# A vision-transformer tower on 8 cores: x loads of images 2 to 7 issued by ScalarE instead of SyncE

### What does this kernel compute?

```python
def reference(x, cls_tok, ...):                      # x: 64 x 12 x 224 x 224, float32
    pooled = x.reshape(64, 12, 14, 16, 14, 16).sum(axis=(3, 5))   # sum each 16x16 patch
    h = einsum('bcij,ce->bije', pooled, channel_weights)          # 196 tokens of width 192
    h = concatenate([cls_tok, h])                                 # 197 tokens
    h = h + attention1(layernorm(h))      # 12 heads, causal, w_attn, b_attn, w_proj, b_proj
    h = h + attention2(layernorm(h))      # 12 heads; qkv = x Wqkv + top-2-of-8 low-rank experts (A, Bm)
    return h
```

### What was edited?

The x loads of images 2 to 7 leave SyncE's program. ScalarE issues each of them ahead of the first of its own operations that is planned at least 150 after the load's number in the plan, with the same wait for the buffer. The loads of images 0 and 1, the weights, the copies of the pieces and the stores stay with SyncE.

```diff
+FROM_ACT = 2
+
+
+def issues_of(n):
+
+    start = -1 if n == 0 else PLAN[ORDER["act"][n - 1][0]][ORDER["act"][n - 1][1]]
+    step, i = ORDER["act"][n]
+    return [(image, t) for image in range(FROM_ACT, N_IMAGES) for t in range(3)
+            if start < PLAN[f"load{t}"][image] + 150 <= PLAN[step][i]]
+
...
                     t = int(step[4])
-                    last = XT * i + t - X_TILES
-                    if last >= 0:
-                        sp.wait_ge(dve_done, at(last // XT, f"pooling{last % XT}"))
-                    sp.dma_start(x_buffer(i, t)[:], x_tile(i, t)).then_inc(x_landed(i, t)[0], 16)
+                    if i < FROM_ACT:
+                        sp.dma_start(x_buffer(i, t)[:], x_tile(i, t)).then_inc(x_landed(i, t)[0], 16)
...
-            for step, i in ORDER["act"]:
+            for n, (step, i) in enumerate(ORDER["act"]):
+                for image, t in issues_of(n):
+                    last = XT * image + t - X_TILES
+                    act.wait_ge(dve_done, at(last // XT, f"pooling{last % XT}"))
+                    act.dma_start(x_buffer(image, t)[:], x_tile(image, t)).then_inc(x_landed(image, t)[0], 16)
```

### Where does the old version spend its time?

How to read it: one execution, slowest core, us unless ns; L and a number is a source line. 1 busy time by engine, 2 the same in 40 slices (tenths; PEclk the granted TensorE clock), 3 DMA queues, 4 the chain that set the end, 5 groups by cost and what they waited for, 6 DMA issues and landing times.

```text
span 362.5 us, 7736 instructions; the slowest of 8 cores (353.7 to 362.5 us)
## 1 busy us (share of the span) xinstructions
PE 297.5 (82%) x3003; PEld 225.4 (62%) x3003; DVE 215.1 (59%) x446; ACT 177.5 (49%) x377; POOL 99.7 (28%) x119
## 2 busy tenths in 40 slices
PE   0778979797897767987999989878899986987774
PEld 0444755566775757765577866746579974856552
DVE  6574425779689942466664887325877536554723
ACT  1822263543653273476476530465867442395650
POOL 6114357998898810100000020100000021010000
PEclk9955578999999995998599998995999997798999
DMA  8899899775564070340000071150000065533010
GB/s 156 184 263 200 208 266 246 200 189 148 170 167 75 33 114 6 74 95 1 2 3 19 2 138 31 36 118 1 3 2 19 17 124 96 100 93 44 2 35 17
DMA packets 24398, 33.50 MB, mean 92 GB/s; under 512 B 9748, under 2 KB 21481, under 8 KB 24362
## 3 DMA queue, kind: packets, MB, share of 16 engines
q1 hardware_dynamic: 24362, 33.01, 40.5%
HBM read 28.15 MB, written 4.84 MB: 91 GB/s over the span
## 4 chain that ended last, share of the span: by engine, by line
PE 48%; ACT 11%; issue 11%; POOL 11%; DMA 8%; DVE 5%; SPq 4%; POOLq 0%; DVEq 0%; ACTq 0%
PE banks L1053 5%; POOL xs L762 5%; DMA kept<-pieces 4%; ACT p L1287 4%; PE banks L838 4%; SPq L641 4%; PE banks L851 4%; DMA stack<-kept 4%; PE banks L1100 4%; PE banks L863 3%; PE banks L825 3%; PE banks L847 3%; POOL xs L768 2%; PE banks L1088 2%; PE banks L859 2%
## 5 line engine op out<-in xcount | busy, mean ns | idle before, releaser
L1491 DVE TENSOR_REDUCE mx<-banks 128x4 f32<-128x788 f32 (+1 forms) x48 | 45.0, 970 | 28.6 <-PE banks L838 28.5
L1388 DVE TENSOR_REDUCE mxn<-banks 128x6 f32<-128x768 f32 (+2 forms) x48 | 38.2, 827 | 27.8 <-PE banks L851 27.7
L1287 ACT ACTIVATE p<-banks 128x788 f32<-128x788 f32 (+1 forms) x48 | 37.3, 822 | 14.1 <-PE banks L825 13.8
L762 POOL TENSOR_TENSOR xs<-xs 112x896 f32<-112x896 f32 x18 | 38.3, 2128 | 3.0 <-DMA xs<-in_x_dram 3.0
L838 PE MATMUL banks<-stack 96*128 96x197 bf16 (+1 forms) x192 | 27.4, 292 | 13.0 <-DMA stack<-kept 11.3
L1212 ACT ACTIVATE p<-banks 69x414 f32<-69x414 f32 (+2 forms) x48 | 26.7, 611 | 16.8 <-PE banks L863 16.6
L785 POOL TENSOR_TENSOR rstd<-rstd,minus_half 128x2 f32<-128x2 f32 x8 | 6.0, 751 | 101.0 <-DVE rstd L1430 101.0
L838 PEld LDWEIGHTS banks<-stack 96*128 96x128 bf16 (+1 forms) x192 | 19.9, 123 | 18.8 <-issue 13.3
L805 PE MATMUL banks<-ident_b 128*128 128x512 bf16 x57 | 18.5, 447 | 15.0 <-DVEq L1323 10.4
L825 PE MATMUL banks<-stack 104*128 104x197 bf16 (+1 forms) x192 | 25.6, 278 | 4.5 <-ACT p L1287 2.2
L1369 DVE TENSOR_REDUCE part<-xs 112x14 f32<-112x448 f32 (+1 forms) x24 | 22.8, 961 | 7.8 <-DMA xs<-in_x_dram 3.9
(11 more groups left out here) (211 smaller groups left out, 648.2 us busy)
## 6 DMA issues: line engine op xcount, KB each, us to landing
xs<-in_x_dram SPq DMA_DIRECT2D x24, 784.0 KB, 8.6
stack<-kept SPq DMA_DIRECT2D x64, 73.9 KB, 3.8
kept<-pieces SPq DMA_DIRECT2D x24, 147.8 KB, 3.2
stack<-kept SPq DMA_DIRECT2D x16, 147.8 KB, 4.1
out_dram<-y SPq DMA_DIRECT2D x8, 96.0 KB
p<-in_L_ffn_Wqkv_dram SPq DMA_DIRECT2D x1, 432.0 KB
out_dram<-y SPq DMA_DIRECT2D x8, 51.8 KB
p<-in_L_attn_w_attn_dram SPq DMA_DIRECT2D x1, 288.0 KB
```

What stands on the lines that cost most here:

```text
L762: pool.tensor_tensor(x_rows[:, 0:XF // 2], x_rows[:, 0:XF // 2], x_rows[:, XF // 2:XF], ALU.add).then_inc(pool_done, 1)
L1287: act.activation(probs[0:rows, 4 * (n % 3):4 * (n % 3) + 4, :], tiles(f"st2_{n}", i, rows)[:, :, 0:T], ACT.Exp, scale=SC2).then_inc(act_do ...
L1388: dve.tensor_reduce(dst, scores, AX.X, ALU.max, negate=True).then_inc(dve_done, 1)
L1491: dve.tensor_reduce(mx[0:rows, n // 3, 4 * (n % 3):4 * (n % 3) + 4], tiles(f"mx2_{n}", i, rows)[:, :, 0:T], AX.X, ALU.max).then_inc(dve_do ...
```

### What were the times without the change?

| | |
|---|---|
| time, median of 5 runs | 367.17 us (364.05 to 369.71) |
| profiled execution, own time | 364.25 us |
| span of its slowest core | 362.5 us (cores: 353.7 to 362.5) |
| TensorE busy | 297.5 us (82%) |
| VectorE busy | 215.1 us (59%) |
| ScalarE busy | 177.5 us (49%) |
| GpSimd busy | 99.7 us (28%), nearly all before 125 us |
| chain that ended last | PE 48%, ACT 11%, issue 11%, POOL 11%, DMA 8%, DVE 5%, SPq 4% |
| x loads | 24 of 784 KB, median 8.6 us from issue to landing |

### What did the forecast say?

It took the DMA engines as full from about 15 to 62 us and GpSimd as busy 38.4 of 42 us from 62 to 104 us. Sum: 367.2 + 1 + 2.3 - 1 = 369.5 us, range 361.5 to 376.

### What happened to the run time?

New time over old: 1.040, so slower.

With the x loads of images 2 to 7 on ScalarE the kernel took 379.9 us (median of 6 runs, 376.98 to 383.03) against 365.56 us of the kernel before, run beside it (median of 10). The ratio is 1.040, with a 95% interval of 1.033 to 1.047: about 14 us slower. In some runs the cores of one die show a lower granted clock and the time is some per cent longer; ratios leave such runs out, and two of the four runs with images 4 to 7 alone on ScalarE (377.3 and 378.2 us) were of this kind.

The account below looks back on a forecast made before the run.

Parts of the forecast that it names:

- The bytes put ahead: About 15 to 62 us, DMA engines full: 1.57 MB of x enter before weights and image 1 are through, taking 6.9 us.
- The share on the path: Weights must be turned before image 1's squares, so a third of the 6.9 us, 2.3 us, was put on the path.
- ScalarE's own cost: 18 added issues on ScalarE of about 0.42 us, 7.6 us in all; by its 11% chain share about 1 us lost.
- The worse case: ScalarE blocked several microseconds by an issue on full queues, giving about 375 us; slower by over 1% had chance 0.37.
- The gain from earlier x tiles: Loads of images 2 and 3 no longer behind SyncE's weights: 0 to -1 us, since little waits for them.
- The rival by which GpSimd starts earlier: x tiles landing some 10 us sooner move the GpSimd-bound stretch forward about 6 us: 361 us; faster by over 1% 0.21.

### Why was the prediction wrong?

It gave 369.5 us with a range of 361.5 to 376, and the kernel took 379.9 us. The sum forecast a loss of 0.6%, and the loss was 4.0%. The direction and the mechanism that it named (x bytes put ahead of the weights in full DMA engines) were right. The size of that one term was not: 2.3 us on the path, where about 12 us were found.

The main cause of the loss: five x tiles of images 2 and 3, which used to wait behind the weights, now pass them on a second queue while the DMA engines are full. From 21 to 36 us SyncE's queue moved 226 GB/s before; after, it moved 129 and ScalarE's queue 133. The last weights are issued at 51.8 instead of 37.2 us (medians of eight cores), TensorE can turn them only then, and all that follows starts 12 us later: the turned Wproj is stored at 57.4 instead of 45.0 us, and the first q and k pieces come at 113.9 instead of 101.9 us. With only the loads of images 2 and 3 on ScalarE the kernel took 375.8 us beside 365.8 us of the kernel before; with only those of images 4 to 7 it took 366.5 and 367.9 us; with all of them on ScalarE, but all except image 2's first tile held until the weights had landed, it took 371.1 us beside 366.9 us. Image 1's own tiles are late too, but not the cause of the 12 us: with only image 2 on ScalarE its pooling ended as late (GpSimd's first halving at 42.2 against 42.5 us), the weights did not, and the first pieces came at 102.8 us.

- **The bytes put ahead.** The step charged two tiles, 1.57 MB and 6.9 us, although the same prediction had four going out early, near 22, 26, 30 and 32 us, ahead of the weights' old finish at 36.9 us; it gave no reason for leaving out two. On the slowest core five went ahead, issued at 22.9, 28.2, 35.0, 39.0 and 44.8 us: every tile that goes ahead makes the weights later, which leaves time for another to pass. Five tiles of 784 KB are 4.0 MB, which at the 249 GB/s of the kernel before is 16 us; the weights' issue moved by 14.6 us. This is the first half of the error.
- **The share on the path.** A third of the delay was put on the path, 2.3 us. Nearly all of it is: of 14.6 us at SyncE 12.4 us arrive at the turned Wproj and 12.0 us at the first pieces. The prediction gave as its reason that the weights must be turned before image 1's squares, and none for the third. The chain of waits of the kernel before holds no weight between 36 and 62 us, so there was room, but only of a few microseconds: with only the loads of image 2 on ScalarE the weights were 5.1 us later and the first pieces 0.9 us (the kernel took 1.05% more time), so about 4 us were absorbed there and about 3 us in the changed kernel. By these numbers room is an amount that is used up once, and no share of the delay. A wait absent from the chain tells that it is not the last, and not by how much. This is the other half.
- **The two together.** With the measured delay of 14.6 us and a third of it on the path the sum would have been 372.1 us, with 6.9 us wholly on the path 374.1 us, with 14.6 us wholly on it 381.8 us. Neither correction alone gives the 379.9 us.
- **ScalarE's own cost.** It was put at 18 issues of 0.42 us, about 1 us on the path. The issues take 0.32 us and run beside operations, ScalarE's busy time is the same (177.3 against 177.5 us), and twelve issues on it (images 4 to 7) left the time within the scatter of the runs. So no run shows this term apart from nothing. The worse case named with it, ScalarE blocked on full queues, did not come: ScalarE's longest single x issue in the changed kernel took 0.40 us, and the 4.27 us of two issues in a row hold the wait for a buffer.
- **The gain from earlier x tiles.** It was put at 0 to 1 us (the sum took the 1), hidden behind GpSimd's wait for ScalarE's squares. There was no gain, and the wait grew: on the slowest core GpSimd halved the first two tiles of image 2 and then stood 9.8 us waiting for those squares, 3.8 us before. The rival by which GpSimd starts earlier, for 361 us, did not come true: its first halving came 8 us later (42.5 against 34.3 us), since it follows image 1's pooling, and image 1 shared the engines too.

The Trainium skill, DMA: Bandwidth & Descriptors, section Issuing engines are not separate DMA queues, says that DMAs started by the scalar, sync or gpsimd engine run on the same 16 DMA engines and interleave, so that a second issuer saves only the time of issuing. The traces agree: from 15 to 37 us the DMA share was 0.99 before and 1.02 after. The section Queues, rings and completion order of the same page of the Trainium skill has each DMA engine alternate between its queues packet by packet. That agrees with the 129 and 133 GB/s of the two queues, and with image 1's late tiles: GpSimd's first halving behind them came 8 us later with a second queue and at its old time with one.

What stays open: the spans grew by 16.4 us at the median of the cores (359.7 to 376.1), 12.0 us of which stand at the first pieces of image 0. With only images 2 and 3 on ScalarE the part behind the first pieces was 258.8 us, against 257.8 us before and 262.2 us in the changed kernel. The changed kernel took about 4 us more than that one (379.9 against 375.8 us), from which it differs by the twelve later loads on ScalarE; alone those cost nothing that the runs show, and why they should cost something beside the early ones was not tried. TensorE's lower granted clock from 62 to 104 us (0.78 against 0.92 on the same core) goes with the waits ahead of it. TensorE was busy 302.2 us at the median of the cores against 294.7 us, with the same matmuls, and how much of the loss this clock makes was not priced by itself.

### What carries over to other kernels?

Before a large load is moved to another queue, look at whether the DMA engines are full there and what stands behind it in the old queue: that order was a priority, and a second queue takes it away. Count the bytes that will pass until the delayed transfers have finished at their new time, not at their old one. A second issuer cost nothing measurable for the loads behind the weights, those of images 4 to 7 here; to use it before that, hold back what isn't needed yet, and not the tile that is needed next.

### What was not expected of the hardware?

An issue of a 784 KB load from ScalarE takes 0.32 us and overlaps a running operation (54.02 and 54.03 us in one trace), so it doesn't show in ScalarE's busy time. An issue on SyncE took far longer while the DMA engines were full, and it is not the size of the transfer that sets it: six weights of 24 KB took 6.1 us to issue before and 11.9 us after (medians of the eight cores), and a 96 KB weight took 3.5 to 6.6 us before and 2.3 to 8.7 us after, by the core, while the 784 KB x loads of the kernel before took 0.31 to 0.85 us each. What sets it no run here shows. One x tile of image 1 issued at 14.1 us landed 22.8 us later; the tile at the same place in the kernel before took about 14 us.
